# Attention loop: the projection in two parts with the output's transpose between them, and new offsets for the stages

## The chip, the core and the metric
One Trainium2 chip, one of its cores. The time is device microseconds for one execution of the whole program, from the launch to the last store. Five engines run their own instruction streams side by side: TensorE (PE; its weight loads are PEld), VectorE (DVE), ScalarE (ACT), GpSimd (POOL) and SyncE (SP, which here only issues DMAs). They wait for one another by semaphores.

## The reference
A tower of layers on 32 sequences of 129 tokens (one class token and 128 others) with 1024 channels. The part that the change touches is the attention layer:

```
h = token kernel, with the class token put ahead of it         # (32, 129, 1024)
x = layernorm(h)
qk = (x @ Wqk.T + bqk) -> q, k;  v = x @ Wv.T + bv             # 8 heads of 16
attn = softmax(q k^T) / sqrt(128)
h = h + (attn v) @ Wo.T + bo
```

A mixture feed-forward layer, a second attention (whose factor `eta` is zero) and a quantized feed-forward layer follow; each starts from a layernorm of `h`.

## The kernel before
The kernel runs phases one after another: tokens, weights, attention (`attend_phase`), then the feed-forward parts. In the attention phase one step of a loop handles one batch: 128 tokens on the 128 partitions, 1024 channels along the free dimension. The class token has been prepared ahead of the loop.

Every engine has a list of stages with offsets, and `pipeline` (L89) unrolls it: in step i a stage with offset -2 works on batch i-2. The first 8 and the last steps are written out, the 20 between them are a hardware loop of two steps a turn. The order within a list is the order in which the engine issues; the only other order is that of the semaphores.

A batch passes through these stages. SP loads x0 (`load`), VectorE takes the row statistics (`norm_a`), POOL makes scale and shift of them (`pow0`), ScalarE normalizes (`norm_x`) and rounds to fp16 (`high`), VectorE keeps the rest as a second fp16 tile (`x_low`). SP transposes both by DMA (`turn_h`, `turn_l`, L892 and L897) into `xTh` and `xTl`; there is one pair of them. TensorE projects (`project`, L913): three columns, q, k and v, each 16 matmuls with `xTh` and 8 with `xTl`. ScalarE makes `qT` and `kEO` (`keys`, L1027), VectorE the values (`keep`). TensorE makes the scores in two halves (`score0`, `score1`, L945). VectorE takes the maxima (`softmax`, L1120), ScalarE the exponentials (`exps`), TensorE transposes them (`turn_p`, L937), ScalarE copies them out (`p_out`, L1010), TensorE multiplies with the values (`values`, L962), VectorE normalizes (`norm_o`, L1105 to L1118: four dependent instructions, the last makes `ao`). TensorE transposes `ao` (`turn_o`, L980), ScalarE and VectorE split it into two fp16 tiles (`o_out`, `o_low`), TensorE applies the output weights (`out_project`, L982), VectorE adds the residual (`residual`, L1076) and takes statistics of the result (`stats_1`). SP stores it (`store`). POOL and ScalarE normalize it for the next layer (`pow1`, `norm_1`, `high_1`), VectorE keeps the rest (`low_1`), SP stores both (`store_pair`), and TensorE and VectorE take its mean (`mean_x`, L967; `mean_out`, L1138).

Two sharings matter. The mean of `mean_x` lies in the third quarter of the PSUM bank of q and k (`means`, L865), and v in the bank of `values`' result. And `y` takes both `turn_o`'s result and `out_project`'s.

TensorE's order in a step i is: project(i), out_project(i-2), turn_p(i-1), mean_x(i-3), score0(i), values(i-1), score1(i), turn_o(i-1).

Of the kernel before, what the change touches and what calls it, by code (L numbers as in the profile page):

```python
# [25 lines left out]
ACT = mybir.ActivationFunctionType  # L26
# [610 lines left out]
def attend_phase(nc, w, ident, carried, dram):  # L637

    with ExitStack() as ctx:
# [197 lines left out]
        with ExitStack() as sub:  # L837
# [39 lines left out]
            with nc.Block() as block:  # L877
                @block.sync
                def _(sp):
# [8 lines left out]
                    def turn_h(b, turn, k):  # L888
                        sp.wait_ge(s["ones16"], 1)
                        sp.wait_ge(s["xh"], b + 1)  # L890
                        sp.wait_ge(s["xT_free"], b + 1)
                        sp.dma_start_transpose(xTh, xh).then_inc(s["xTh"], 16)  # L892
# [13 lines left out]
                    pipeline(sp, [(store_pair, -3), (load, 3), (turn_h, 1), (turn_l, 1), (store, -2), (reload, 0)], 8, 28)  # L906
# [5 lines left out]
                def _(pe):  # L912
                    def project(b, turn, k):  # L913
                        pe.wait_ge(s["xTh"], 16 * (b + 1))
                        after(pe, s["kv"], b)
                        after(pe, s["qk"], b)
                        after(pe, s["o2"], b - 1)
                        after(pe, s["mean"], b - 3)
                        for j in range(3):
                            out = qkv[:, j, :] if j < 2 else vnew  # L920
                            for kt in range(KT):
                                for part in range(2):
                                    l, r = ((wpair[:, part, j, kt, :], xTh[:, kt, :]) if j < 2 else
                                            (xTh[:, kt, :], wvp[:, part, kt, :]))
                                    pe.matmul(out, l, r, start=(kt == 0 and part == 0), stop=False)  # L925
                            if j == 0:
                                pe.wait_ge(s["xTl"], 16 * (b + 1))
                            for kt in range(KT):
                                l, r = ((wpair[:, 0, j, kt, :], xTl[:, kt, :]) if j < 2 else (xTl[:, kt, :], wvp[:, 0, kt, :]))
                                last = pe.matmul(out, l, r, start=False, stop=(kt == KT - 1))  # L930
                        last.then_inc(s["qkv"], 1)
# [35 lines left out]
                    def mean_x(b, turn, k):  # L967
                        pe.wait_ge(s["xl1l"], b + 1)
                        pe.wait_ge(s["qk"], capped(b + 4))
                        after(pe, s["mean"], b)  # L970
                        for kt in range(KT):
                            cols = slice(kt * P, (kt + 1) * P)
                            pe.matmul(means[:, kt:kt + 1], xl1h[k % 2][:, cols], ones16[:], start=True, stop=False)
                            last = pe.matmul(means[:, kt:kt + 1], xl1l[k % 2][:, cols], ones16[:], start=False, stop=True)
                        last.then_inc(s["meant"], 1)
# [6 lines left out]
                    def out_project(b, turn, k):  # L982
                        pe.wait_ge(s["aoTl"], b + 1)
                        for half in range(2):
# [7 lines left out]
                    pipeline(pe, [(project, 0), (out_project, -2), (turn_p, -1), (mean_x, -3), (score0, 0), (values, -1),  # L992
                                  (score1, 0), (turn_o, -1)], 8, 28)

                @block.scalar
                def _(act):
# [30 lines left out]
                    def keys(b, turn, k):  # L1027
                        act.wait_ge(s["qkv"], b + 1)
                        after(act, s["s1"], b)
                        act.activation(qT[:], qkv[:, 0, :], ACT.Identity, bias=bqk[:, 0:1], scale=unscale[:])\  # L1030
                           .then_inc(s["xT_free"], 1)
                        for parity in range(2):
                            last = act.activation(kEO[:, parity, :], qkv[:, 1, :], ACT.Identity, bias=kb[:, parity:parity + 1],
                                                  scale=kus[:, parity:parity + 1])
                        last.then_inc(s["qk"], 1)

                    def exps(b, turn, k):
                        act.wait_ge(s["ntop"], b + 1)
                        act.activation(p[k % 2][:, :, T], p[k % 2][:, :, T], ACT.Exp).then_inc(s["pc"], 1)
                        for h in range(HEADS):  # L1040
                            last = act.activation(p[k % 2][:, h, 0:P], scores[:, h, :], ACT.Exp, bias=ntop[:, h:h + 1])
                        last.then_inc(s["p"], 1)
                    pipeline(act, [(keys, 0), (p_out, -1), (norm_x, 2), (high, 2), (norm_1, -2), (o_out, -1), (high_1, -2), (exps, 0)],
                             8, 28)

                @block.gpsimd
                def _(pool):
# [17 lines left out]
                    pipeline(pool, [(pow0, 2), (pow1, -2)], 8, 28)  # L1065

                @block.vector
                def _(dve):
                    dve.memset(ones16[:], 1.0).then_inc(s["ones16"], 1)
                    dve.memset(tick[:], 0.0).then_inc(s["xT_free"], 1)  # L1070

                    def residual(b, turn, k):
                        dve.wait_ge(s["y"], b + 1)
                        dve.wait_ge(s[f"x0r_{k}"], 16 * (turn + 1))
                        after(dve, s[f"stored{k}"], 16 * turn)
                        dve.scalar_tensor_tensor(x1[k][:], y[:], yun[:], x0r[k][:], ALU.mult, ALU.add).then_inc(s["x1"], 1)  # L1076
# [6 lines left out]
                    def keep(b, turn, k):  # L1083
                        dve.wait_ge(s["qkv"], b + 1)
# [53 lines left out]
                    def mean_out(b, turn, k):  # L1138
# [3 lines left out]
                    pipeline(dve, [(norm_a, 2), (o_low, -2), (x_low, 1), (low_1, -3), (keep, 0), (residual, -2), (mean_out, -3),  # L1142
                                   (stats_1, -2), (norm_o, -1), (softmax, 0)], 8, 28)
# [883 lines left out]
```

## Time and profile before

| | |
|---|---|
| median of 3 runs | 2054.44 us (2050.63 to 2057.86) |
| the profiled execution | 2054.09 us, span 2052.2 us |
| mean granted TensorE clock | 0.884 |
| PE busy | 1733.1 us (84%) |
| PEld busy | 1137.7 us (55%) |
| DVE busy | 1493.6 us (73%) |
| ACT busy | 831.1 us (40%) |
| POOL busy | 178.6 us (9%) |

The span is what lies between the first and the last instruction of the profiled execution; its own time is 1.89 us longer. Busy times are unions, so overlapping matmuls count once. The granted clock is a share of 2.4 GHz: 1.00 is 2.4 GHz, 0.50 is 1.2 GHz, and a mean between them tells how long it stood at each. The attention loop takes about a fifth of the span.

### The profile page before, as it was taken

What the parts mean: (1) busy time and instruction counts of PE and PEld (TensorE: products, weight loads), DVE (VectorE), ACT (ScalarE), POOL (GpSimd) and SP (SyncE); (2) the same over time, 40 slices, a digit from 0 to 9 for tenths busy, and PEclk for the clock granted to TensorE, in tenths of its full rate; (3) what the DMA queues carried; (4) which work ended last, traced back from release to release, by engine and by line L of the source; (5) the groups of instructions that cost most, each with busy time, mean ns of one, the idle gap of its engine ahead of it and who ended that gap; (6) DMA issues with size and microseconds to landing.
All of it is one profiled execution on the core that took longest, in us unless ns stands there. A gap on an engine that the chain in (4) does not pass through costs nothing. (4 is left out here: it accounts for less than half of the span.)

```text
span 2052.2 us, 36333 instructions
## 1 busy us (share of the span) xinstructions
PE 1733.1 (84%) x13844; PEld 1137.7 (55%) x13844; DVE 1493.6 (73%) x3124; ACT 831.1 (40%) x1337; POOL 178.6 (9%) x278
## 2 busy tenths in 40 slices
PE   2578543999999996819999999999999999999853
PEld 2467433777777784305555556555565555555411
DVE  7999376677777775364777878778787787877844
ACT  6798452666666662030323223232232322323210
POOL 1000001122222210000000000000000000000000
PEclk7789756898888895759999999999999999999966
DMA  1144732776666664022424334243342424324120
GB/s 44 41 124 106 233 140 58 168 203 190 199 198 187 187 186 149 8 67 51 90 61 98 73 82 97 62 97 67 87 95 58 102 61 93 88 67 103 37 46 13
DMA packets 333642, 211.10 MB, mean 103 GB/s; under 512 B 282104, under 2 KB 303872, under 8 KB 333568
## 3 DMA queue, kind: packets, MB, share of 16 engines
q1 hardware_dynamic: 333264, 209.97, 39.4%
q8 instruction: 48, 0.79, 0.2%
q10 hardware_dynamic: 304, 0.13, 0.1%
q14 instruction: 26, 0.21, 0.0%
HBM read 75.50 MB, written 67.44 MB: 70 GB/s over the span
## 5 line engine op out<-in xcount | busy, mean ns | idle before, releaser
L1706 ACT ACTIVATE tw_q<-tw_yb 128x1024 bf16<-128x1024 f32 x32 | 33.8, 1057 | 430.8 <-DVE tw_yb L1493 430.8
L1587 PE MATMUL tw_h<-w_w,tw_qT 128*128 128x512 bf16 x512 | 120.9, 391 | 13.2 <-DMA tw_qT<-tw_q 7.6
L1655 PE MATMUL tw_h<-w_w,tw_q2T 128*128 128x512 bf16 x512 | 121.3, 392 | 10.3 <-DMA tw_q2T<-tw_q 10.3
L925 PE MATMUL at_qkv<-at_xT,at_wpair 128*128 128x128 f16 x1024 | 102.9, 280 | 26.7 <-DMA at_xT<-w_ffn 22.5
L1564 PE MATMUL tw_ubank<-w_ffn 128*128 128x128 f16 x512 | 89.7, 223 | 39.5 <-DMA w_ffn<-xp_scratch 37.5
L1718 POOL TENSOR_TENSOR tw_s<-tw_v,tw_mhalf 128x1 f32<-128x1 f32 x32 | 48.7, 1521 | 757.5 <-DVE tw_v L1504 757.5
L925 PEld LDWEIGHTS at_qkv<-at_xT,at_wpair 128*128 128x128 f16 x1024 | 92.5, 131 | 31.3 <-issue 27.3
L1678 ACT ACTIVATE tw_hb<-tw_hb 128x1024 f32<-128x1024 f32 x32 | 33.8, 1057 | 160.6 <-DVE tw_hb L1774 160.6
L1643 PE MATMUL tw_y<-w_ffn,tw_uTh 128*128 128x512 f16 x256 | 97.2, 380 | 0.0
L1576 PE MATMUL tw_y<-w_ffn 128*128 128x512 f16 x256 | 97.0, 379 | 0.0
L1577 PE MATMUL tw_y<-w_ffn 128*128 128x512 f16 x256 | 97.0, 379 | 0.0
L1578 PE MATMUL tw_y<-w_ffn 128*128 128x512 f16 x256 | 97.0, 379 | 0.0
L1576 PE MATMUL tw_y<-w_ffn,tw_xT 128*128 128x512 f16 x256 | 97.0, 379 | 0.0
L1577 PE MATMUL tw_y<-w_ffn,tw_xT 128*128 128x512 f16 x256 | 97.0, 379 | 0.0
L1578 PE MATMUL tw_y<-w_ffn,tw_xT 128*128 128x512 f16 x256 | 97.0, 379 | 0.0
L1645 PE MATMUL tw_y<-w_ffn,tw_uTl 128*128 128x512 f16 x256 | 97.0, 379 | 0.0
L1644 PE MATMUL tw_y<-w_ffn,tw_uTh 128*128 128x512 f16 x256 | 97.0, 379 | 0.0
L1587 PEld LDWEIGHTS tw_h<-w_w,tw_qT 128*128 128x128 bf16 x512 | 51.2, 100 | 78.0 <-DMA tw_qT<-tw_q 14.1
L1655 PEld LDWEIGHTS tw_h<-w_w,tw_q2T 128*128 128x128 bf16 x512 | 51.3, 101 | 75.0 <-DMA tw_q2T<-tw_q 10.8
L1818 DVE TENSOR_SCALAR tw_sums<-tw_rrs 1x1 f32 (+1 forms) x32 | 4.5, 142 | 118.1 <-PE tw_ubank L1625 118.1
L1565 PE MATMUL tw_ubank<-w_ffn 128*128 128x128 f16 x512 | 89.6, 223 | 0.0
L1566 PE MATMUL tw_ubank<-w_ffn 128*128 128x128 f16 x512 | 89.6, 223 | 0.0
(566 smaller groups left out, 5023.1 us busy)
## 6 DMA issues: line engine op xcount, KB each, us to landing
w_ffn<-x_scratch SPq DMA_DIRECT2D x64, 512.0 KB, 4.3
x_scratch<-tok_st SPq DMA_DIRECT2D x64, 256.0 KB, 4.3
x_scratch<-w_ffn SPq DMA_DIRECT2D x32, 512.0 KB, 3.1
xp_scratch<-w_ffn SPq DMA_DIRECT2D x32, 512.0 KB, 3.1
tw_x<-x_scratch SPq DMA_DIRECT2D x32, 512.0 KB, 4.5
out<-tw_ob SPq DMA_DIRECT2D x32, 512.0 KB, 5.0
wt_w<-in_L_ffn_w SPq DMA_DIRECT2D x16, 512.0 KB, 5.2
wt_org<-in_L_ffn_W_org SPq DMA_DIRECT2D x8, 512.0 KB, 3.6
```

The source lines that it names most:

```text
L925: pe.matmul(out, l, r, start=(kt == 0 and part == 0), stop=False)
L1564: pe.matmul(ubank[:, j, :], hi, xT[odd][:, kt, :], start=(kt == 0), stop=False)
L1565: pe.matmul(ubank[:, j, :], hi, xT[odd][:, KT + kt, :], start=False, stop=False)
L1566: last = pe.matmul(ubank[:, j, :], lo, xT[odd][:, kt, :], start=False, stop=(kt == KT - 1))
L1576: pe.matmul(y[:, cols], xT[odd][:, kt, :], hi, start=(kt == 0), stop=False)
L1577: pe.matmul(y[:, cols], xT[odd][:, kt, :], lo, start=False, stop=False)
L1578: pe.matmul(y[:, cols], xT[odd][:, KT + kt, :], hi, start=False, stop=False)
L1587: last = pe.matmul(h[:, cols], qT[:, kt, :], w["w1"][:, kt, cols], start=(kt == 0), stop=(kt == KT - 1))
L1643: pe.matmul(y[:, cols], uTh[:, j, :], hi, start=False, stop=False)
L1644: pe.matmul(y[:, cols], uTh[:, j, :], lo, start=False, stop=False)
L1645: last = pe.matmul(y[:, cols], uTl[:, j, :], hi, start=False, stop=(j == RT - 1))
L1655: last = pe.matmul(h[:, cols], q2T[:, kt, :], w["w3"][:, kt, cols], start=(kt == 0), stop=(kt == KT - 1))
```

## The change
`project` becomes two stages. `project_q` makes the q column alone and waits for `xTh`, for `keys` of the batch before, and for a count of b-4 in `mean` (it was b-3); in both orders this is what the step before has fed. `project_kv` makes k and v. Between them TensorE runs `turn_o` of two batches back. `mean_x` goes to the end of the step and one batch further back; `out_project` goes behind `turn_p`. TensorE's order in a step i is then: project_q(i), turn_o(i-2), project_kv(i), turn_p(i-1), out_project(i-2), score0(i), values(i-1), score1(i), mean_x(i-4).

The semaphore `xT_free`, which `qT` raised, is gone: `turn_h` waits for `qkv`, which the last matmul of v raises and which starts one higher. The other engines' lists are reordered, and many stages have other offsets. `residual` gets a wait for `norm_1` of the batch before last.

```diff
@@ -888,7 +888,7 @@
                     def turn_h(b, turn, k):
                         sp.wait_ge(s["ones16"], 1)
                         sp.wait_ge(s["xh"], b + 1)
-                        sp.wait_ge(s["xT_free"], b + 1)
+                        sp.wait_ge(s["qkv"], b + 1)
                         sp.dma_start_transpose(xTh, xh).then_inc(s["xTh"], 16)
 
                     def turn_l(b, turn, k):
@@ -903,32 +903,38 @@
                     def store_pair(b, turn, k):
                         sp.wait_ge(s["xl1l"], b + 1)
                         sp.dma_start(dram["xp"][b], w["head"][:, k % 2, :].bitcast(F16)).then_inc(s[f"paired{k % 2}"], 16)
-                    pipeline(sp, [(store_pair, -3), (load, 3), (turn_h, 1), (turn_l, 1), (store, -2), (reload, 0)], 8, 28)
+                    pipeline(sp, [(store_pair, -5), (load, 3), (turn_h, 1), (turn_l, 1), (store, -3), (reload, 0)], 8, 28)
                     for odd in range(2):
                         sp.wait_ge(s[f"stored{odd}"], 16 * (B // 2))
                         sp.wait_ge(s[f"paired{odd}"], 16 * (B // 2))
 
                 @block.tensor
                 def _(pe):
-                    def project(b, turn, k):
+                    def column(b, j):
+                        out = qkv[:, j, :] if j < 2 else vnew
+                        for kt in range(KT):
+                            for part in range(2):
+                                l, r = ((wpair[:, part, j, kt, :], xTh[:, kt, :]) if j < 2 else
+                                        (xTh[:, kt, :], wvp[:, part, kt, :]))
+                                pe.matmul(out, l, r, start=(kt == 0 and part == 0), stop=False)
+                        if j == 0:
+                            pe.wait_ge(s["xTl"], 16 * (b + 1))
+                        for kt in range(KT):
+                            l, r = ((wpair[:, 0, j, kt, :], xTl[:, kt, :]) if j < 2 else (xTl[:, kt, :], wvp[:, 0, kt, :]))
+                            last = pe.matmul(out, l, r, start=False, stop=(kt == KT - 1))
+                        return last
+
+                    def project_q(b, turn, k):
                         pe.wait_ge(s["xTh"], 16 * (b + 1))
+                        after(pe, s["qk"], b)
+                        after(pe, s["mean"], b - 4)
+                        column(b, 0)
+
+                    def project_kv(b, turn, k):
+                        column(b, 1)
                         after(pe, s["kv"], b)
-                        after(pe, s["qk"], b)
                         after(pe, s["o2"], b - 1)
-                        after(pe, s["mean"], b - 3)
-                        for j in range(3):
-                            out = qkv[:, j, :] if j < 2 else vnew
-                            for kt in range(KT):
-                                for part in range(2):
-                                    l, r = ((wpair[:, part, j, kt, :], xTh[:, kt, :]) if j < 2 else
-                                            (xTh[:, kt, :], wvp[:, part, kt, :]))
-                                    pe.matmul(out, l, r, start=(kt == 0 and part == 0), stop=False)
-                            if j == 0:
-                                pe.wait_ge(s["xTl"], 16 * (b + 1))
-                            for kt in range(KT):
-                                l, r = ((wpair[:, 0, j, kt, :], xTl[:, kt, :]) if j < 2 else (xTl[:, kt, :], wvp[:, 0, kt, :]))
-                                last = pe.matmul(out, l, r, start=False, stop=(kt == KT - 1))
-                        last.then_inc(s["qkv"], 1)
+                        column(b, 2).then_inc(s["qkv"], 1)
 
                     def turn_p(b, turn, k):
                         pe.wait_ge(s["p"], b + 1)
@@ -966,7 +972,7 @@
 
                     def mean_x(b, turn, k):
                         pe.wait_ge(s["xl1l"], b + 1)
-                        pe.wait_ge(s["qk"], capped(b + 4))
+                        pe.wait_ge(s["qk"], capped(b + 5))
                         after(pe, s["mean"], b)
                         for kt in range(KT):
                             cols = slice(kt * P, (kt + 1) * P)
@@ -989,8 +995,8 @@
                             last = pe.matmul(y[:, cols], ones3[:], bo3[:, cols], start=False, stop=True)
                         last.then_inc(s["y"], 1)
                     pe.wait_ge(s["ones16"], 1)
-                    pipeline(pe, [(project, 0), (out_project, -2), (turn_p, -1), (mean_x, -3), (score0, 0), (values, -1),
-                                  (score1, 0), (turn_o, -1)], 8, 28)
+                    pipeline(pe, [(project_q, 0), (turn_o, -2), (project_kv, 0), (turn_p, -1), (out_project, -2), (score0, 0),
+                                  (values, -1), (score1, 0), (mean_x, -4)], 8, 28)
 
                 @block.scalar
                 def _(act):
@@ -1025,10 +1031,9 @@
                         act.activation(aoTh[:], y[:, 0:P], ACT.Copy).then_inc(s["aoTh"], 1)
 
                     def keys(b, turn, k):
-                        act.wait_ge(s["qkv"], b + 1)
+                        act.wait_ge(s["qkv"], b + 2)
                         after(act, s["s1"], b)
-                        act.activation(qT[:], qkv[:, 0, :], ACT.Identity, bias=bqk[:, 0:1], scale=unscale[:])\
-                           .then_inc(s["xT_free"], 1)
+                        act.activation(qT[:], qkv[:, 0, :], ACT.Identity, bias=bqk[:, 0:1], scale=unscale[:])
                         for parity in range(2):
                             last = act.activation(kEO[:, parity, :], qkv[:, 1, :], ACT.Identity, bias=kb[:, parity:parity + 1],
                                                   scale=kus[:, parity:parity + 1])
@@ -1040,8 +1045,8 @@
                         for h in range(HEADS):
                             last = act.activation(p[k % 2][:, h, 0:P], scores[:, h, :], ACT.Exp, bias=ntop[:, h:h + 1])
                         last.then_inc(s["p"], 1)
-                    pipeline(act, [(keys, 0), (p_out, -1), (norm_x, 2), (high, 2), (norm_1, -2), (o_out, -1), (high_1, -2), (exps, 0)],
-                             8, 28)
+                    pipeline(act, [(high_1, -4), (exps, -1), (o_out, -2), (keys, 0), (norm_x, 2), (p_out, -1), (norm_1, -3),
+                                   (high, 2)], 8, 28)
 
                 @block.gpsimd
                 def _(pool):
@@ -1062,17 +1067,18 @@
                         pool.tensor_tensor(nb0[:], mv[:, 0:1], rstd8[:], ALU.mult).then_inc(s["nb0p"], 1)
                         pool.wait_ge(s["nb0p"], b + 1)
                         pool.tensor_tensor(nb0[:], nb0[:], mone[:], ALU.mult).then_inc(s["nb0"], 1)
-                    pipeline(pool, [(pow0, 2), (pow1, -2)], 8, 28)
+                    pipeline(pool, [(pow1, -3), (pow0, 3)], 8, 28)
 
                 @block.vector
                 def _(dve):
                     dve.memset(ones16[:], 1.0).then_inc(s["ones16"], 1)
-                    dve.memset(tick[:], 0.0).then_inc(s["xT_free"], 1)
+                    dve.memset(tick[:], 0.0).then_inc(s["qkv"], 1)
 
                     def residual(b, turn, k):
                         dve.wait_ge(s["y"], b + 1)
                         dve.wait_ge(s[f"x0r_{k}"], 16 * (turn + 1))
                         after(dve, s[f"stored{k}"], 16 * turn)
+                        after(dve, s["xl1"], b - 1)
                         dve.scalar_tensor_tensor(x1[k][:], y[:], yun[:], x0r[k][:], ALU.mult, ALU.add).then_inc(s["x1"], 1)
 
                     def stats_1(b, turn, k):
@@ -1081,7 +1087,7 @@
                         stats(dve, "l1", b, x1[k], st1, mv1, ve1)
 
                     def keep(b, turn, k):
-                        dve.wait_ge(s["qkv"], b + 1)
+                        dve.wait_ge(s["qkv"], b + 2)
                         dve.scalar_tensor_tensor(cs[:, :, bass.ds(b, 1), :].rearrange("p c a h -> p c (a h)"),
                                                  vnew[:, P:].rearrange("p (c h) -> p c h", c=2), uun[:], cb[:],
                                                  ALU.mult, ALU.add).then_inc(s["cs"], 1)
@@ -1139,8 +1145,8 @@
                         dve.wait_ge(s["meant"], b + 1)
                         dve.tensor_scalar(mean[:, :, bass.ds(b, 1)], means.unsqueeze(2), 1.0 / X_SCALE, None, ALU.mult)\
                            .then_inc(s["mean"], 1)
-                    pipeline(dve, [(norm_a, 2), (o_low, -2), (x_low, 1), (low_1, -3), (keep, 0), (residual, -2), (mean_out, -3),
-                                   (stats_1, -2), (norm_o, -1), (softmax, 0)], 8, 28)
+                    pipeline(dve, [(stats_1, -3), (o_low, -2), (low_1, -4), (keep, 0), (norm_a, 3), (residual, -2), (mean_out, -4),
+                                   (softmax, 0), (norm_o, -1), (x_low, 2)], 8, 28)
 
 
         with ExitStack() as sub:
```

## Rows read from the trace of the kernel before

**Rows 1.** Page, busy tenths and clock tenths in 40 slices.
```profile
PE   2578543999999996819999999999999999999853
...
PEclk7789756898888895759999999999999999999966
```

**Rows 2.** Stretches: us, busy (instructions) PE PEld DVE ACT POOL, PEclk, DMA share, GB/s.
```profile
411.17:773.89 362.72, 344.58 (x3700) 287.09 (x3699) 273.98 (x691) 235.40 (x483) 84.67 (x157) 0.88 0.66 192
```

**Rows 3.** TensorE timeline: start, us, line, result, operands, count [idle before].
```profile
545.17 0.71 PE L945 MATMUL at_scores<-at_kEO,at_qT 32*128 32x128 f32 x8
546.20 0.33 PE L980 MATMUL at_y<-ident,at_ao 128*128 128x128 f32 x1 [0.31 <-DVE at_ao L1117]
546.51 1.86 PE L925 MATMUL at_qkv<-at_xT,at_wpair 128*128 128x128 f16 x16
...
549.02 1.50 PE L925 MATMUL at_qkv<-at_xT,at_wpair 128*128 128x128 f16 x16
...
552.30 0.38 PE L986 MATMUL at_y<-at_wop,at_aoTh 128*128 128x512 f16 x1
...
554.43 1.09 PE L937 MATMUL at_big<-ident,w_wqkv 128*128 128x128 f32 x8
...
556.72 1.95 PE L962 MATMUL at_small<-at_vall,at_pT 128*128 x16 [0.18 <-ACT at_pT L1010]
558.60 0.71 PE L945 MATMUL at_scores<-at_kEO,at_qT 32*128 32x128 f32 x8
...
560.44 1.89 PE L925 MATMUL at_qkv<-at_xT,at_wpair 128*128 128x128 f16 x16 [0.48 <-issue]
```

**Rows 4.** Stretches around the low clock, in three periods.
```profile
546.52:549.93 3.41, 3.41 (x34) 3.41 (x34) 3.26 (x12) 3.38 (x11) 0.40 (x1) 0.50 0.45 153
...
411.17:413.40 2.23, 1.44 (x17) 1.06 (x17) 2.02 (x6) 0.36 (x1) 0.31 (x2) 1.00 0.64 153
...
463.52:464.60 1.08, 0.77 (x10) 0.58 (x9) 0.90 (x4) 0.45 (x1) 0.36 (x2) 1.00 0.87 249
```

**Rows 5.** One period at the full clock: stretch, and TensorE timeline.
```profile
438.52:450.15 11.63, 11.23 (x138) 9.21 (x137) 10.14 (x26) 8.59 (x18) 3.22 (x7) 1.00 0.60 191
...
439.75 1.05 PE L925 MATMUL at_qkv<-at_xT,at_wpair 128*128 128x128 f16 x16
...
442.43 1.16 PE L925 MATMUL at_small<-at_wvp,at_xT 128*128 128x144 f16 x16
...
443.93 0.38 PE L986 MATMUL at_y<-at_wop,at_aoTh 128*128 128x512 f16 x1
```

**Rows 6.** Timelines of VectorE, and of TensorE at 555.36.
```profile
544.28 0.29 DVE L1108 TENSOR_TENSOR w_wqkv<-w_wqkv,at_vcs 128x136 f32<-128x136 f32 x1
545.28 0.30 DVE L1112 TENSOR_TENSOR at_o<-at_small,w_wqkv 128x136 f32<-128x136 f32 x1 [0.71 <-PE at_small L962]
...
546.06 0.68 DVE L1122 TENSOR_REDUCE at_top<-at_scores 128x4 f32<-128x512 f32 x1
...
547.73 0.69 DVE L869 BATCH_NORM_STATS2 at_st<-w_ffn 128x6 f32<-128x512 f32 x1
...
556.04 0.17 DVE L1140 TENSOR_SCALAR at_mean<-at_qkv 128x8 f32 x1 [0.22 <-PE at_qkv L974]
...
555.36 0.17 PE L973 MATMUL at_qkv<-at_ones,w_ffn 128*128 128x1 f16 x1
```

**Rows 7.** ScalarE timeline.
```profile
367.30 0.46 ACT L1030 ACTIVATE at_qT<-at_qkv,at_bqk,at_unscale 128x128 f32<-128x128 f32 x1 [1.67 <-PE at_small L930]
...
368.34 1.03 ACT L1010 ACTIVATE at_pT<-at_big 128x1024 f32<-128x1024 f32 x1
369.24 1.25 ACT L1000 ACTIVATE at_xl<-w_ffn,at_nb,at_rstd 128x1024 f32<-128x1024 f32 x1
```

**Rows 8.** DMA issues, 480 to 730: count, median us to landing.
```profile
at_xT<-w_ffn SPq DMA_TRANSPOSE x36, 5.1
```

**Rows 9.** SyncE timeline, the last store of the loop.
```profile
801.27 0.33 SPq L905 DMA_DIRECT2D xp_scratch<-w_ffn  x1
```

## The prediction, made before the change was run
> **What bounds the kernel now.** I read the page's forty slices first: from slice 8 to 15 TensorE is busy nine tenths and more, and yet its granted clock stands at 0.8 to 0.9 [rows 1]. That stretch is the attention loop, 32 batches in a row. The table by stretches gives its steady part from batch 4's score1 to batch 31's: 27 periods in 362.72 us, 13.43 us each, TensorE busy for 344.58 us, clock 0.88 [rows 2]. The reader is to see a loop with hardly a gap on TensorE that still loses time, to the clock.
>
> TensorE's timeline of one period shows where [rows 3]. After score1 (545.17) the array waits 0.31 us for VectorE's `ao`, turns it (546.20), and starts the next projection at 546.51. Its first column, 24 matmuls, takes 2.51 us there. The stretch table has a granted clock of 0.50 (the lower level, 1.2 GHz) from 546.52 to 549.93, 3.41 us, beginning 1.35 us after score1 started; in other periods the same stretch begins between 1.08 (463.52 to 464.60) and 2.23 us (411.17 to 413.40) after it [rows 4]. One period, 438.52 to 450.15, ran wholly at 2.4 GHz and took 11.63 us; there two columns took 2.68 us, so 1.34 each, and v 1.50 [rows 5]. So nearly every period pays 1.2 us on the first column, some more on k, and every second one another 0.48 us of issue wait at the loop's jump (560.44, [rows 3]): together the 1.8 us between 11.63 and 13.43.
>
> **The change, part by part.** I follow one period of the new order from the start of score1(b), t = 0, all at 2.4 GHz.
>
> mean_x now follows score1. The trace has no such pair; score1 takes 0.71 us with its drain [rows 3], so mean_x starts at 0.5 to 0.71; I take 0.55, as neighbouring groups overlap by 0.06 to 0.16 (values takes 1.95 us, score1 starts 1.88 after it, [rows 3]).
>
> A new wait follows: project_q(b+1) asks for a count of b-3 in `mean`, and mean_x(b-4), which has just run, feeds the last of it. Today the stage that feeds this wait runs ahead of score0, 3 us earlier. mean_out starts 0.68 us after mean_x starts and takes 0.17 [rows 6]: 1.40 us. Behind the wait stands all of TensorE. The q column starts at 1.46 and lasts 1.34 [rows 5], to 2.80, or 2.51 [rows 3], to 3.97, where the clock is low.
>
> turn_o(b-1) comes next, and it needs `ao`. On VectorE mean_out is now ahead of softmax, and softmax ahead of norm_o. So: softmax starts at 1.40 and holds the engine 1.67 us (546.06 to 547.73), norm_o's first product 0.33 with its semaphore (it runs 0.29), and from its second product to turn_o's start 0.92 us (545.28 to 546.20) [rows 3, 6]. turn_o starts at 4.32. This is the new stall: TensorE idles 1.52 us between q and turn_o at full clock, 0.35 at low clock. It is larger than the 0.31 us that the change takes away, and it is also where the slow q column disappears: q may take 2.51 us and nothing is later for it. The loop's 0.48 us falls into the same slack.
>
> From there TensorE is dense: turn_o 0.31, k 1.34, v 1.50, turn_p 0.93 (554.43 to mean_x at 555.36), out_project 2.13 (552.30 to 554.43), score0 0.55 [rows 3, 5, 6]: 4.32 + 0.31 + 1.34 + 1.50 = 7.47 when v is done, 8.40, 10.53, and values at 11.08. values needs pT. On ScalarE keys takes 1.04, then norm_x, now ahead of p_out, about 1.1 (it runs 1.25 with its drain), then p_out 1.03 [rows 7]: 7.67 + 1.04 + 1.1 + 1.03 = 10.84 and 0.1 to the array. Just in time; each 0.1 us later there costs 0.1. values to score1 is 1.88 [rows 3]: the next score1 starts at 12.96.
>
> The low clock that is left: a stretch of 3.41 us that begins 1.35 us after score1, as in the period shown, ends at 4.76, 0.13 us into k, which starts at 4.63; half of that is lost. Bounds: 0 (begins by 1.22) and 0.5 (begins at 2.23, ends at 5.64). I take 0.1, near the row of the middle [rows 3, 4]: period 13.06 against 13.43, times 27: -10.1 us.
>
> What else moves, at no cost. exps(b) opens ScalarE's step and o_out follows: p is ready at about 5.5, two microseconds ahead of turn_p, and o_low has until 8.40. On VectorE x_low, stats_1, o_low, low_1, keep, norm_a and residual follow norm_o; it is busy 273.98 us in 27 periods, 10.15 each [rows 2], so a period of 13 leaves 2.9 us, which lie before mean_out. On SP the waits of store_pair (-5) and store (-3) are on things done a step before, so the two loads and two stores of 512 KB follow the transposes and no longer stand in front of them. turn_h waits for the projection itself and not for qT, 0.46 us earlier [rows 7]. A transpose lands 5.1 us after issue [rows 8]: 7.67 + 5.1 = 12.8, wanted at 12.96 + 1.46 = 14.42, so it has 1.6 us to spare; the second, issued behind it and wanted 0.9 us later, has less. POOL's chains are a step earlier. The cover for all of it is the same 1.5 us of idle array before turn_o; without it each comes out at its own size.
>
> Start: for the first batches there is no mean_x, so softmax starts at about 0.9 and not 1.40: 0.5 us in each of three periods, and 0.46 us once for turn_h: -2 (0 to -4). Tail: stats, norm_1, high_1 and low_1 run one or two steps later, and out_project(30) now stands behind turn_p(31) where it ran beside softmax(31); at the tail's clock (0.5 in slice 16, [rows 1]) one out_project, 2.13 us at 2.4 GHz, is up to 4.3 us. From score1(31) to the last store_pair it is 27.4 us now (773.89, where the stretch of [rows 2] ends, to 801.27, [rows 9]); +3 (0 to 4.3).
>
> Sum against the profiled execution's 2054.09 us (span 2052.2): -10.1 - 2 + 3 = -9.1, so 2045. The median shown, 2054.44, is 0.35 above that execution; I leave it at 2045.
>
> **The rivals.**
> A, the clock gives back the gain. If the low stretch begins 2.23 us after score1 in most periods, the period is 13.46: 27 x 0.03 = +0.8, with start and tail 2056, no change. For it: the new q column keeps the array dense for 1.3 us after score1's group, which may put the drop later. Against: the middle row of the three sits at 1.35 [rows 3, 4].
> B, slower: the low stretch slides behind turn_o. Two breaks a period (before q, before turn_o) replace one, and every microsecond by which it begins later than 1.22 costs half of one. The break-even is a begin at about 2.2; at 3.5 it ends at 6.91, 1.14 us on k and v, period 14.1: 27 x 0.67 = +18, 2073. Wholly on k, v and turn_p it is 1.7 us, 14.67, +33, 2088. For it: an idle array ahead of turn_o that no period has today. Against: the period that stayed at 2.4 GHz had a q column begun at 439.75 with little ahead of it [rows 5].
> The Trainium skill's Perfetto Trace Analysis, Matmul Optimizations, speaks against the change here: TensorE scales its power with its use, so matmuls should run back to back in batches, and this splits a batch of 72. By that rule B is the case. The trace agrees that density matters, but its unsplit batch loses the clock in nearly every period too.
> C, the VectorE chain is longer than the sum. From score1 to turn_o it is 4.32 us of single hops, against 1.03 now. If mean_out is held up or pT is late by 0.4 us in all, the period is 13.46, again no change; at 0.8, 2067.
> D, the transposes bind: with a landing of 7 us the first is 0.3 us late for q, the second more; q's slack of 1.5 us takes this up at full clock, but not at low clock: up to 0.5 us a period, 2045 to 2058.
>
> **How the numbers follow.** The forecast, 2036 to 2050, has 0.58; A 0.20; B 0.10; C and D together 0.12, of which a quarter slower, a third faster. A measurement of this kernel tells about 0.3%, 6 us, from no change. So faster 0.62, same 0.25, slower 0.13. The best bounds (no low clock on k, mean_x at 0.5, start -4, tail 0) give a period of 12.91 and 2054.1 - 14 - 4 = 2036, and I go 2 below; towards A and the mild edge of B it is 2060. Range 2034 to 2060.
>
> **What would show it.** After: a steady period near 13.0; an idle array of 0.3 to 1.5 us before turn_o, ended by VectorE's `ao`; about 0.4 us before the q column, ended by mean_out; the 0.50 clock lying on q and hardly on k; out_project, turn_p and score0 without gaps. Wrong if the wait before turn_o is over 2 us, if k or v runs at 1.2 GHz in most periods, or if q waits for the transposes.

## The result and the profile after

The changed kernel takes 2071.21 us (median of 5 runs, 2068.02 to 2080.27) against 2057.54 (5 runs): ratio 1.0082, interval 1.0052 to 1.0112. A second set, on another occasion, gave 2072.98 against 2054.19, ratio 1.0087 (1.0068 to 1.0106). The forecast was 2045, range 2034 to 2060. The kernel became slower by 0.8 to 0.9%.

The profiled execution took 2080.27 us, span 2078.4. The page's slices, which answer to [rows 1]:

```profile
PE   2678544999999995737999999999999999999853
...
PEclk7799656887777786568999999999999999999966
```

TensorE is as busy as before in the attention loop, but its clock stands at 0.7 and 0.8 there in most slices, where it stood at 0.8 and 0.9. The stretches, in the columns of [rows 2]: the steady part from batch 4's score1 to batch 31's, then two single periods, then the low-clock stretch in each of these.

```profile
410.64:795.64 385.00, 365.55 (x3700) 309.60 (x3700) 268.18 (x686) 231.07 (x484) 65.90 (x153) 0.78 0.61 179
438.70:451.41 12.71, 12.32 (x138) 10.38 (x137) 10.05 (x26) 8.66 (x19) 2.35 (x6) 0.87 0.70 207
567.27:582.33 15.06, 13.95 (x138) 11.89 (x137) 10.16 (x26) 8.66 (x20) 2.92 (x6) 0.77 0.58 173
439.76:443.17 3.41, 3.02 (x31) 2.69 (x28) 2.99 (x11) 1.37 (x7) 0.00 (x0) 0.50 0.99 351
569.48:576.31 6.83, 6.12 (x56) 5.79 (x54) 5.96 (x16) 2.45 (x10) 1.68 (x2) 0.50 0.42 150
```

27 periods take 385.00 us, 14.26 each against 13.43 [rows 2], at a clock of 0.78 against 0.88. TensorE's idle time in them is 19.45 us, against 18.14 before: nearly all of the 22.28 us more is time in which the array is busy, with the same 3700 matmuls. (A q column that runs slowly where the array would else wait counts as busy.) The two periods shown are the ends of what there is. From 438.70 on there is one low stretch of 3.41 us, as long as each of the 25 in the steady part before, and the period is 12.71, the shortest. From 567.27 on the stretch is 6.83 us, twice as long, and the period is 15.06, the longest. 22 of the 27 stretches are of the long kind, in the second profile too. The five periods with a short stretch (they start at 410.64, 438.70, 741.34, 769.71 and 782.46) last 13.01 us on average.

TensorE's timeline of the good period, which answers to [rows 3] (start, us, line, result and operands, count, idle before):

```profile
438.70 0.71 PE L951 MATMUL at_scores<-at_kEO,at_qT 32*128 32x128 f32 x8
439.34 0.18 PE L979 MATMUL at_qkv<-at_ones,w_ffn 128*128 128x1 f16 x1
...
440.25 1.86 PE L919 MATMUL at_qkv<-at_xT,at_wpair 128*128 128x128 f16 x16 [0.36 <-DVE at_mean L1146]
...
443.01 0.39 PE L986 MATMUL at_y<-ident,at_ao 128*128 128x128 f32 x1
443.23 1.06 PE L919 MATMUL at_qkv<-at_xT,at_wpair 128*128 128x128 f16 x16
...
444.57 1.16 PE L919 MATMUL at_small<-at_wvp,at_xT 128*128 128x144 f16 x16
...
446.07 1.04 PE L943 MATMUL at_big<-ident,w_wqkv 128*128 128x128 f32 x8
...
451.41 0.71 PE L951 MATMUL at_scores<-at_kEO,at_qT 32*128 32x128 f32 x8
```

This is the period that was forecast, and it came out a little shorter than forecast. q lies in the low stretch (it takes 2.76 us to the start of turn_o, 440.25 to 443.01), k has the full clock (1.34), v too (1.50).

The same rows of a bad period:

```profile
567.27 0.71 PE L951 MATMUL at_scores<-at_kEO,at_qT 32*128 32x128 f32 x8
567.92 0.18 PE L979 MATMUL at_qkv<-at_ones,w_ffn 128*128 128x1 f16 x1
...
568.84 1.35 PE L919 MATMUL at_qkv<-at_xT,at_wpair 128*128 128x128 f16 x16 [0.37 <-DVE at_mean L1146]
...
571.76 0.47 PE L986 MATMUL at_y<-ident,at_ao 128*128 128x128 f32 x1 [0.71 <-DVE at_ao L1123]
572.02 1.91 PE L919 MATMUL at_qkv<-at_xT,at_wpair 128*128 128x128 f16 x16
...
574.58 1.99 PE L919 MATMUL at_small<-at_wvp,at_xT 128*128 128x144 f16 x16
...
576.91 1.04 PE L943 MATMUL at_big<-ident,w_wqkv 128*128 128x128 f32 x8
...
582.33 0.71 PE L951 MATMUL at_scores<-at_kEO,at_qT 32*128 32x128 f32 x8
```

Here the clock falls at 569.48, 2.21 us after score1, when half of q is done, and is back only at 576.31: k takes 2.56 us and v 2.33. Ahead of k the array has waited for mean_out (0.37) and for `ao` (0.71).

TensorE's waits for mean_out and for `ao` over the steady part, in the changed kernel and, in the last line, in the kernel before (us in total, times, longest; one wait may be noted at the matmul or at its weight load):

```profile
PE at_qkv L919 <- DVE at_mean L1146: 11.0, 27, 0.5
...
PEld at_y L986 <- DVE at_ao L1123: 8.3, 17, 1.2
...
PE at_y L986 <- DVE at_ao L1123: 7.2, 15, 0.9
```

```profile
PE at_y L980 <- DVE at_ao L1117: 8.4, 27, 0.3
```

The wait for mean_out is new. At the matmul the wait for `ao` is no larger in sum than the one that it replaces; it comes less often and is longer when it comes.

The loop as a whole, from its first load to the first DMA of the phase behind it, grew from 467.21 us (337.94 to 805.15) to 490.07 (339.86 to 829.93): 22.86 us. The rest of the profiled execution's difference (26.2) lies outside the loop, 1.9 us ahead of it and 1.4 behind.

### The profile page after: what moved, and what is told of

It is laid out like the page before. It is cut to its first block and busy times, and to the rows that moved or that the text cites. A ratio compares the mean times of both kernels' runs of the same rounds, so it can differ in the third digit from the quotient of the medians.

```text
span 2078.4 us, 36473 instructions
## 1 busy us (share of the span) xinstructions
PE 1751.5 (84%) x13844; PEld 1157.9 (56%) x13844; DVE 1488.9 (72%) x3124; ACT 826.6 (40%) x1337; POOL 158.8 (8%) x278
## 5 line engine op out<-in xcount | busy, mean ns | idle before, releaser
L1593 PE MATMUL tw_h<-w_w,tw_qT 128*128 128x512 bf16 x512 | 121.2, 392 | 12.7 <-DMA tw_qT<-tw_q 7.1
```

Of the source, the lines that this page charges most:

```text
L1593: last = pe.matmul(h[:, cols], qT[:, kt, :], w["w1"][:, kt, cols], start=(kt == 0), stop=(kt == KT - 1))
```

## The experiments

Two theories. **Clock**: the new waits and the thin work around them (values, score1, mean_x) keep the granted clock low for 6.83 us instead of 3.41, and k and v pay. **Chain**: the longer VectorE chain from mean_x to turn_o is the loss by itself, and the clock only follows. The table has the mean length of each piece of a period, start to start, over 27 periods from batch 4's score1 on, worked out from TensorE's timelines, and the number of low-clock stretches that begin in them by their length, counted from stretch tables of 0.25 us steps; mean_x and added matmuls behind score1 count as "score1 to q".

| kernel | period | score1 to q | q to turn_o (or k) | k | v | clock | low stretches 3.41, 6.83 | ratio to before (95%) |
|---|---|---|---|---|---|---|---|---|
| before | 13.43 | 1.51 with turn_o | 4.11 with k | | 1.50 | 0.88 | 25, 0 | 1 |
| changed | 14.26 | 1.80 | 2.83 | 2.11 | 1.76 | 0.78 | 5, 22 | 1.0082 (1.0052-1.0112) |
| norm_o first | 13.57 | 1.92 | 2.21 | 2.12 | 1.57 | 0.80 | 8, 17 | 0.9994 (0.9978-1.0009) |
| mean_x early | 13.67 | 0.82 | 3.13 | 1.75 | 1.74 | 0.83 | 18, 9 | 1.0022 (1.0012-1.0032) |
| 16 matmuls added | 13.61 | 1.88 | 3.11 | 1.44 | 1.50 | 0.87 | 9, 9 | 1.0006 (0.9996-1.0016) |
| no split | 13.65 | 1.88 | 4.38 with k | | 1.50 | 0.81 | 13, 13, one of 10.24 | 1.0015 (0.9999-1.0030) |
| both (norm_o first, mean_x early) | 12.89 | 0.85 | 2.11 | 1.78 | 1.51 | 0.84 | 10, 11 | 0.9851 (0.9805-0.9897) |
| both, again | 12.54 | 0.78 | 2.01 | 1.70 | 1.52 | 0.87 | 11, 7, one of 23.89 | 0.9855 (0.9831-0.9878) |
| both, no split | 12.38 | 0.76 | 3.70 with k | | 1.50 | 0.88 | 11, 6 | 0.9863 (0.9848-0.9879) |
| split alone on before | 14.52 | 1.78 | 2.43 | 1.93 | 1.68 | 0.83 | 12, 14 | 1.0142 (1.0127-1.0156) |

**norm_o ahead of softmax.**

```diff
-   (softmax, 0), (norm_o, -1), (x_low, 2)
+   (norm_o, -1), (softmax, 0), (x_low, 2)
```


> The changed kernel with norm_o ahead of softmax in VectorE's list (as before), so that ao is ready before the q column ends. Clock theory (the low clock lasts 6.83 us a period because the dense projection is broken and thin work, two waits and a slow q stand together): q, turn_o and k become one dense group, the low stretch falls back to 3.41 us, period about 13.2, 2045 to 2055 us. Chain theory (the longer VectorE chain from mean_x to turn_o is the loss, the clock only follows): the 2.83 us from q's start to turn_o's start shrink to the column itself, 1.4 to 2.5 us, and the period falls by that difference whatever the clock does, to 13.4 to 13.9; the low stretch stays at 6.83 us.

2055.58 us, no difference from before. The period falls by 0.69 us, 0.62 of it between q and turn_o, and k stays at 2.12: 17 of 25 low stretches are still of the long kind. That is the chain theory's forecast (13.4 to 13.9, clock unchanged); the clock theory's 13.2 and a single stretch did not come.

**mean_x early.**

```diff
-   (out_project, -2), (score0, 0), (values, -1), (score1, 0), (mean_x, -4)
+   (out_project, -2), (mean_x, -4), (score0, 0), (values, -1), (score1, 0)
```


> The changed kernel with mean_x between out_project and score0, so that nothing stands between score1 and the q column and softmax does not wait for mean_out; norm_o stays behind softmax. Chain theory: score1 to turn_o shrinks from 4.63 us by about 0.8, period 13.4, 2045 to 2052 us. Clock theory: turn_o's wait stays (q ends, then about 1.5 us of idle array at full clock), and the thin work moves only to the other side of score0; the low stretch stays at 6.83 us in most periods, period 13.6 to 14.2, 2055 to 2070 us.

2058.90 us. score1 to q falls by 0.98 us. But the period falls only to 13.67, which with its time lies in the clock theory's ranges: q to turn_o grew by 0.30, and the array's wait for `ao` from 7.2 to 16.2 us in 27 periods. The clock theory's reason did not come, though: the long stretches, expected in most periods, fall from 22 to 9, which the chain theory had no reason for either. So a longer wait for `ao` does not by itself bring more of them.

**Added matmuls.** They do nothing for the result; 8 stand behind mean_x, 8 behind the q column.

```diff
+   def fill(b, turn, k):
+       for j in range(8):
+           pe.matmul(big[:, 0, :], wpair[:, 0, 0, j % KT, :], wpair[:, 0, 1, j % KT, :], start=True, stop=True)
...
    column(b, 0)
+   for j in range(8):
+       pe.matmul(qkv[:, 3, :], wpair[:, 0, 0, j % KT, :], xTh[:, j % KT, :], start=True, stop=True)
...
-   (score1, 0), (mean_x, -4)
+   (score1, 0), (mean_x, -4), (fill, 0)
```


> The changed kernel with 16 more matmuls a step, 128x128 fp16, whose results nobody reads: 8 behind mean_x, where TensorE waits for mean_out, and 8 behind the q column, where it waits for ao. They are 0.9 us of added work at full clock, 1.7 at the lower one. Clock theory: the added density ends the second low stretch in many periods, k and v run at full clock again, period 13.3 to 13.9 although there is more work, 2045 to 2065 us. Chain theory: the clock is not the cause, the matmuls fill waits at best and lengthen the period otherwise: 14.3 to 14.9, 2071 to 2090 us.

2057.89 us: with 16 matmuls more in each step the kernel is 13 us faster than the changed one (medians), as the clock theory alone expected. The stretch, 27 periods, and TensorE's timeline of one of them (L987 and L933 are the added matmuls):

```profile
409.39:776.88 367.49, 359.20 (x4133) 309.62 (x4132) 267.39 (x686) 231.80 (x484) 66.16 (x153) 0.87 0.63 188
```

```profile
558.50 0.71 PE L953 MATMUL at_scores<-at_kEO,at_qT 32*128 32x128 f32 x8
...
559.55 0.61 PE L987 MATMUL at_big<-at_wpair 128*128 128x128 f16 x8
560.07 1.07 PE L919 MATMUL at_qkv<-at_xT,at_wpair 128*128 128x128 f16 x16
...
561.42 0.61 PE L933 MATMUL at_qkv<-at_xT,at_wpair 128*128 128x128 f16 x8
562.98 0.32 PE L992 MATMUL at_y<-ident,at_ao 128*128 128x128 f32 x1 [0.95 <-DVE at_ao L1129]
563.14 1.06 PE L919 MATMUL at_qkv<-at_xT,at_wpair 128*128 128x128 f16 x16
...
564.48 1.16 PE L919 MATMUL at_small<-at_wvp,at_xT 128*128 128x144 f16 x16
```

q to turn_o is still 2.9 us here, and `ao` still keeps the array waiting for 0.95; the chain is as long as ever. But k takes 1.34 and v follows after it at full clock. In the mean of 27 periods k and v are 0.93 us shorter than in the changed kernel (2.11 + 1.76 to 1.44 + 1.50), and 0.36 go back into the longer way to turn_o and the added work. The time at low clock falls from 167 us in the 27 periods (5 x 3.41 + 22 x 6.83) to 92 (9 x 3.41 + 9 x 6.83). The period shown is one of 9 that run at full clock up to their last 0.3 to 0.8 us. Each of them ends with a long stretch, which lies on values, score1, mean_x and the next q and not on k and v:

```profile
570.98:577.81 6.83, 6.83 (x71) 6.50 (x71) 3.94 (x12) 3.67 (x11) 0.00 (x0) 0.50 0.76 258
```

These 9 periods are also the only ones in which the matmul still waits for `ao` (the same columns as above):

```profile
PE at_y L992 <- DVE at_ao L1129: 7.9, 9, 1.0
```

So this run doesn't show the wait to be harmless: behind it k and v keep their clock, and a long low stretch comes later in the period. That the added matmuls give clock back is shown; which of their two places did it was not tried.

**No split.** turn_o behind project_kv, all else as changed.

```diff
-   (project_q, 0), (turn_o, -2), (project_kv, 0), (turn_p, -1)
+   (project_q, 0), (project_kv, 0), (turn_o, -2), (turn_p, -1)
```


> The changed kernel with turn_o behind project_kv, so that the 72 matmuls of the projection are one batch again; mean_x, the wait for mean_out and VectorE's order stay. Clock theory: one low stretch of 3.41 us a period as before, k at full clock for most of it; score1 to q 1.5, q 2.5, k 1.6, v 1.5, turn_o 0.3, turn_p 0.9, a wait of about 0.5 for aoTl, out_project 2.0, score0 0.8, values 1.9: 13.4, 2048 to 2058 us. Chain theory: the chain to turn_o is covered by k and v, period 12.7 to 13.2 whatever the clock, and 13.8 if the low stretch stays at 6.83 us.

2058.55 us, period 13.65. The wait for `ao` goes, and q, k and v run in one batch; long and short low stretches stand about one to one. The time is just above the clock theory's 2048 to 2058, the period between the chain theory's 13.2 and 13.8; this run doesn't decide between them. With the two waits in the changed kernel, undoing the split gives back 12.7 us.

**Both undone**, the two edits together on the changed kernel, and the same once more:

```diff
-   (out_project, -2), (score0, 0), (values, -1), (score1, 0), (mean_x, -4)
+   (out_project, -2), (mean_x, -4), (score0, 0), (values, -1), (score1, 0)
...
-   (softmax, 0), (norm_o, -1), (x_low, 2)
+   (norm_o, -1), (softmax, 0), (x_low, 2)
```

> The changed kernel with norm_o ahead of softmax and mean_x between out_project and score0: the split projection and the other offsets stay, the two new waits of TensorE go. If the two causes add up (long VectorE chain, and the clock on k and v), S to q falls to 0.8 as with mean_x early, q to turn_o to 2.2 or less as with norm_o first, and k and v lose one low stretch: period 12.8 to 13.3, 2035 to 2050 us. If the clock keeps its 6.83 us in every second period, 13.4 to 13.6 as in each of the two alone, 2054 to 2060 us.

> The changed kernel with norm_o ahead of softmax and mean_x between out_project and score0 once more, for a narrower interval: its four runs spread over 22 us (2014.67 to 2036.9). 2022 to 2038 us, ratio to the kernel before 0.983 to 0.991.

2030.39 us, and 2027.09 the second time (ratio 0.9855, 0.9831 to 0.9878). The period is 12.89 in the first profile, whose execution was the slowest of its four, and 12.54 in the second: the two gains alone (0.69 and 0.59) add up to 1.28, and 1.37 and 1.72 came. The medians say the same: 15.6 and 12.3 us alone, 41 to 46 together. So the first forecast is met and passed; the two edits together bring more than their sum. The first profile's stretch, where TensorE is busy for every one of the 347.98 us and 11 of 21 low stretches are still long:

```profile
405.47:753.45 347.98, 347.98 (x3701) 295.20 (x3700) 266.34 (x686) 229.96 (x483) 65.41 (x153) 0.84 0.67 198
```

**Added matmuls elsewhere.** The same kind of matmul, 6 behind score0 and 8 behind score1, in the version with both undone and in the kernel before, and twice as many in the kernel before (12 and 16). On the kernel before the edit is:

```diff
+   def fill0(b, turn, k):
+       for j in range(6):
+           pe.matmul(scores[:, 2, :], wpair[:, 0, 0, j % KT, :], wpair[:, 0, 1, j % KT, :], start=True, stop=True)
+   def fill1(b, turn, k):
+       for j in range(8):
+           pe.matmul(big[:, 0, :], wpair[:, 0, 0, j % KT, :], wpair[:, 0, 1, j % KT, :], start=True, stop=True)
...
-   (score0, 0), (values, -1), (score1, 0), (turn_o, -1)
+   (score0, 0), (fill0, 0), (values, -1), (score1, 0), (fill1, 0), (turn_o, -1)
```

> The same (norm_o first, mean_x early) with 14 added matmuls a step whose results nobody reads, 6 behind score0 and 8 behind score1, 0.8 us of work at full clock. Clock theory: the thin part between out_project and the next q column becomes dense enough, the clock stays up in most periods, period 12.0 to 12.6, 2015 to 2035 us. If the clock does not decide, 0.3 to 0.8 us longer than without them.

> The kernel before with the same 14 added matmuls a step, 6 behind score0 (where TensorE waits 0.2 us for pT) and 8 behind score1 (where it waits 0.3 us for ao). Clock theory: low stretches become rare, period 11.9 to 12.5 against 13.43, 2025 to 2040 us, with more work. Against it: the period stays at 13.4 to 13.7, 2056 to 2065 us.

> The kernel before with 28 added matmuls a step, 12 behind score0 and 16 behind score1, 1.6 us at full clock, of which 0.5 lie in waits. Clock theory: no low stretch at all in the steady part, period 11.63 + 1.1 = 12.7, so less than the kernel before but more than with 14 if those are enough: 2035 to 2045 us. Against it: 14.5 and more, 2085 us.

Both undone with 14: 2041.17 us, longer than without, against the clock theory's 2015 to 2035; period 13.14, although the clock rose to 0.88. Before with 14: 2044.71 us, ratio 0.9953 (0.9939 to 0.9968), 11.5 us gained where the clock theory had 16 to 31; the period fell only to 13.28, where it had 11.9 to 12.5. Before with 28: 2058.71 us, no difference, period 13.63, and ten low stretches where none was expected. Added matmuls do raise the clock (0.88 to 0.89 and 0.92 in the kernel before), but most of the price is paid in array time; in the version whose array has no idle time they cost 11 to 14 us.

**The split by itself**, on the kernel before (project_q, project_kv and turn_o's place, and with it o_out's):

```diff
-   (project, 0), (out_project, -2), (turn_p, -1), (mean_x, -3), (score0, 0), (values, -1), (score1, 0), (turn_o, -1)
+   (project_q, 0), (turn_o, -2), (project_kv, 0), (out_project, -2), (turn_p, -1), (mean_x, -3), (score0, 0), (values, -1), (score1, 0)
...
-   (keys, 0), (p_out, -1), (norm_x, 2), (high, 2), (norm_1, -2), (o_out, -1), (high_1, -2), (exps, 0)
+   (o_out, -2), (keys, 0), (p_out, -1), (norm_x, 2), (high, 2), (norm_1, -2), (high_1, -2), (exps, 0)
```


> The kernel before with the split alone: project_q, turn_o of two batches back, project_kv; o_out moves to the head of ScalarE's step. Order and offsets of all else are those of before, so softmax waits for no mean and norm_o comes ahead of it. If the split itself breaks the batch and costs the clock, the low stretches are 6.83 us and the period 13.6 or more, 2058 us and above. If the split is harmless and the loss of the change came from the two waits alone, the wait for ao goes (0.5 us a period), period 12.7 to 13.1, 2033 to 2045 us.

The split alone is the slowest kernel of all, 2084.98 us. That is in the first forecast's range, with 14 of 26 low stretches long, but neither forecast had the main reason: the q column waits for the transposes, in 20 periods at the matmul and in 13 at its weight load. Its waits over the steady part:

```profile
DVE at_aoTl L1104 <- ACT at_aoTh L1031: 76.6, 27, 4.9
...
PE at_qkv L919 <- DMA at_xT<-w_ffn: 25.5, 20, 2.8
...
SPq L905 <- DVE w_ffn L1100: 216.1, 27, 8.9
```

By the waits of the other queues: store_pair stands on SP ahead of the transposes and waits for low_1 (216.1 us in 27 periods); low_1 stands behind o_low on VectorE, and o_low waits for `aoTh` (76.6 us), which ScalarE now writes a step later. SP waits for low_1 in the kernel before too (186.1 us); what differs is when the wait ends. The transpose of a period is issued 11.4 us after score1 (573.10 to 584.50), and 8.5 us in the kernel before (558.60 to 567.12). In the changed kernel, where store_pair is at -5 and `turn_h` waits for the projection, SP waits for that instead, and q for no transpose. The chain is read from the waits; undoing it alone was not tried.

**Both undone, no split.** On the version with both undone:

```diff
-   (project_q, 0), (turn_o, -2), (project_kv, 0), (turn_p, -1)
+   (project_q, 0), (project_kv, 0), (turn_o, -2), (turn_p, -1)
```


> The changed kernel with norm_o first, mean_x early and turn_o behind project_kv: no split, no new waits, the other offsets of the change. If the split is what gains in the version with both undone (12.89 us a period), this one is longer, 13.2 to 13.5, 2043 to 2054 us; if the offsets and the earlier turn_h gain, it is the same, 12.7 to 13.0, 2025 to 2038 us.

The kernel takes 2026.64 us, as with the split (2027.09). Its steady part is the shortest seen, again without idle array. The profiled execution, 2018.50, was the fastest of its four, while those of the version with the split were 2036.90 and 2027.28, so the periods of the two (12.38 against 12.89 and 12.54) stand further apart than their medians:

```profile
403.84:738.07 334.23, 334.23 (x3700) 282.22 (x3700) 265.81 (x686) 230.32 (x483) 53.08 (x153) 0.88 0.70 207
```

So what the change brings lies outside the split, 1.4%: in the new offsets and orders, which were not tried one by one. The 18.14 us of idle array that the kernel before has in these 27 periods are gone, of 28.49 us that the steady part is shorter. The split adds nothing measurable to them, and the two waits cost more than all of it.

**The changed kernel again.**

> The changed kernel itself once more, since the execution that was profiled is the slowest of its five. If the trace read so far is typical, the steady periods are 13.9 to 14.3 us with the low clock in stretches of 6.83 us in most of them, 2066 to 2078 us; if it was an outlier, the stretches are of 3.41 us and the period is near 13.4.

2072.98 us, period 14.26, piece for piece the same means. The trace read above is typical.

## Why the prediction was wrong

It said faster, by the sum of the period's pieces; the sign was wrong. Step by step:

- What bounds the kernel before: right. The kernels that lose less to the clock and to waits are faster with the same work.
- The new wait for `mean` and mean_x behind score1: 1.46 us to q were forecast, 1.80 came. score1 took 0.83 with mean_x behind it instead of 0.55: it takes 0.65 at full clock, and about 1.15 in the ten periods where it now runs at the lower one. The wait itself is as forecast (0.36 and 0.37 in the periods shown).
- q to turn_o, the VectorE chain: 2.86 forecast, 2.83 measured. From score1 to turn_o it is 4.31 us in the good period, 4.32 forecast. Rival C, which doubted this, was wrong.
- turn_p, out_project, score0, values: 5.49 forecast from turn_p to score1; 5.49 measured (0.87 + 1.82 + 0.82 + 1.98, where 0.93, 2.13, 0.55 and 1.88 had been forecast). That the sum is exact is luck: out_project is 0.31 shorter, score0 0.27 longer.
- Start and tail: -2 and +3 forecast. From the loop's first load to batch 4's score1 the time fell by 2.45 us (73.23 to 70.78); from the last score1 to the next phase it grew by 3.03 (31.26 to 34.29).
- The transposes: q waited for mean_out and not for them; rival D did not come, though it does in the split alone. In the stretch of [rows 8] they landed 3.3 us after issue (median), not the 5.1 carried over.
- "The low clock that is left", 0.1 us a period, is the step that failed. I carried over a stretch of 3.41 us and let only its start vary, so that at most 1 us of k could fall into it. (The bounds of the start were those of three periods; the 25 stretches before begin 0.72 to 2.23 us after score1.) The stretch lasts 6.83 us in most periods. k takes 2.11 us for 1.34, v 1.76 for 1.50, score1 0.83 for 0.65, values 1.98 for 1.88: 1.31 us, as much as lies between the forecast at full clock (12.96) and the 14.26 measured. One of the prediction's own signs of being wrong came with it: k runs slower than at full clock in 25 of the 27 periods.
- So the slow q column was hidden as said, and where the stretch stayed short the sum held (13.01 on average, 13.06 forecast; all five lie in steps that are written out, and at the same five places the kernel before takes 12.77). What makes the stretch long is not settled. Idle array alone does not: with both waits undone the array is never idle, and 11 of 21 stretches are long. Of the two waits, the one for mean_out, with mean_x behind score1, goes with the long stretches more: 17 and 13 where it stays and the one for `ao` goes (norm_o first, no split), 9 where it goes and the one for `ao` grows (mean_x early).

The right answer stood among the rivals: B, the low stretch on k and v, at 0.10, priced at +18 to +33 us; +22.3 came in the 27 periods. Its reason was named (two breaks for one, an idle array that no period had). But it let a stretch of 3.41 us slide to a later place, and what came was a stretch of twice the length; that its price was met is partly luck. It was set low because of a single period that kept the clock, and because no row before showed a longer stretch, which is no reason: no row before had such a wait either. The single period has one like it, from 749.20 on, and both lie where the steps are written out; in the hardware loop of the kernel before every period has its low stretch:

```profile
749.20:760.84 11.64, 11.23 (x139) 9.21 (x138) 8.67 (x21) 7.00 (x17) 0.93 (x4) 1.00 0.64 182
```

The Trainium skill's rule on back-to-back batches (Perfetto Trace Analysis, Matmul Optimizations) pointed the right way here: the trace agrees in the changed kernel, clock 0.78. But not by the split alone, to which I applied it: with the waits in place undoing the split gives back 12.7 us, and with the waits undone a split batch costs nothing (2027.09 against 2026.64).

Chain or clock? Both, and they don't separate cleanly. Putting norm_o first shortens the chain and the period by about the same 0.6 to 0.7 with the clock little changed (0.78 to 0.80); adding matmuls leaves the chain and gives back the clock. At full clock the chain does cost: the forecast's sum is 12.96 there, and the kernel before takes 11.63. But without the 1.31 us of low clock on k, v, score1 and values the mean period would be 12.95, less than the 13.43 of the kernel before; so, as far as the pieces can be added, the loss against that kernel needs the longer stretch. What stays open is why the low stretch is long in one period and short in another. The two periods shown have the same groups and nearly the same waits up to the q column (0.36 and 0.37 us ahead of it), and the clock fell 1.06 us after score1 started in the good one and 2.21 in the bad one. But when it fell doesn't tell them apart: the short stretch of the period from 741.34 on begins 2.21 us after score1 too, and the long one of the period from 466.33 on 0.74 us after it. In both profiles of the changed kernel all 19 stretches of the hardware loop's periods (466.33 to 741.34 in the first) are long, and the five short ones lie where the steps are written out; what the loop adds there was not tried.

## What to carry to other kernels

Don't carry a low-clock stretch over to a new order with its old length: here it became twice as long, and the matmuls behind the stall that hid the slow column paid for it. Price that case before calling a stall free, and take the evidence from the steps that the loop repeats, not from those written out ahead of it. When a change moves a dozen stages, undo the added waits one by one: here the offsets were worth 1.4% and two waits on VectorE hid it. In this kernel taking the mean's small matmuls away from their place between score1 and q gained 12.3 us by itself, and putting norm_o, for which TensorE waits, ahead of softmax 15.6 us.

## What was not expected of the hardware

Matmuls that compute nothing made two kernels faster, by 13 us in the changed kernel (medians) and by 0.5% in the kernel before. And nearly all low stretches of the steady parts lasted 3.41 or 6.83 us, in the kernel before only the first; so a period whose stretch becomes the long one can lose over a microsecond at once, without any of its work or waits having grown by that.
